# Moving one rotary sum of a local attention stage from VectorE to GpSimd

**Profiler page.** How to read it: one execution, slowest core, us unless ns; L and a number is a source line. 1 busy time by engine, 2 the same in 40 slices (tenths; PEclk the granted TensorE clock), 3 DMA queues, 4 the chain that set the end, 5 groups by cost and what they waited for, 6 DMA issues and landing times.

```text
span 2321.4 us, 91758 instructions
## 1 busy us (share of the span) xinstructions
PE 2180.2 (94%) x39684; PEld 1681.4 (72%) x39684; DVE 1928.7 (83%) x2638; ACT 1704.0 (73%) x3504; POOL 1247.7 (54%) x685
## 2 busy tenths in 40 slices
PE   4789999998599999999999999999999999999996
PEld 2233333332389888888888888888888888888885
DVE  7687877775588888888888888888888888888887
ACT  3445667667278788788887887887887887887885
POOL 4601001000467667667676666776676776676771
PEclk8899999999699999999999999999999999999998
DMA  5401203001011112111121112111121111211111
GB/s 133 58 2 17 28 2 43 2 2 47 10 35 35 30 44 68 33 35 35 48 62 35 31 34 62 51 35 33 32 62 51 34 33 33 70 43 32 33 34 31
DMA packets 69736, 89.23 MB, mean 38 GB/s; under 512 B 23638, under 2 KB 38484, under 8 KB 69316
## 3 DMA queue, kind: packets, MB, share of 16 engines
q1 hardware_dynamic: 63191, 73.42, 12.2%
q0 software_dynamic: 6064, 9.92, 3.3%
q10 hardware_dynamic: 79, 0.02, 0.0%
HBM read 28.56 MB, written 4.39 MB: 14 GB/s over the span
## 4 chain that ended last, share of the span: by engine, by line
PE 45%; DVE 39%; issue 11%; ACT 2%; POOL 1%; DMA 1%; DVEq 0%; ACTq 0%; POOLq 0%; SPq 0%
PE bank L1127 7%; PE bank L1110 7%; PE bank L1134 5%; PE bank L1017 5%; PE bank L977 5%; PE bank L999 4%; DVE arena L1532 4%; DVE arena L1462 4%; DVE arena L1501 4%; DVE arena L1469 4%; DVE arena L1551 3%; DVE arena L1482 3%; PE bank L1090 3%; DVE arena L1522 3%; DVE arena L1348 3%
## 5 line engine op out<-in xcount | busy, mean ns | idle before, releaser
L721 POOL TENSOR_TENSOR arena<-arena 128x1024 f32<-128x1024 f32 x192 | 537.9, 2801 | 170.4 <-ACT arena L833 170.4
L789 ACT ACTIVATE arena<-bank 128x512 f32<-128x512 f32 (+3 forms) x640 | 317.7, 550 | 200.0 <-PE bank L999 121.4
L1110 PE MATMUL bank<-ident,arena 128*128 128x128 f32 x3072 | 427.4, 278 | 22.2 <-DVE arena L1482 8.4
L858 ACT ACTIVATE arena<-bank 128x512 f32<-128x512 f32 x768 | 415.0, 601 | 7.2 <-PE bank L1110 5.8
L1348 DVE TENSOR_REDUCE arena<-bank 128x1 f32<-128x1024 f32 (+7 forms) x384 | 335.6, 908 | 91.8 <-PE bank L980 53.6
L1110 PEld LDWEIGHTS bank<-ident,arena 128*128 128x128 f32 x3072 | 338.3, 141 | 74.3 <-DVE arena L1501 29.7
L833 ACT ACTIVATE arena<-bank 128x1024 f32<-128x1024 f32 x192 | 195.5, 1018 | 258.7 <-PE bank L1090 257.7
L1090 PE MATMUL bank<-wqk,arena 128*128 128x256 f32 (+1 forms) x1776 | 377.6, 358 | 3.4 <-DVE arena L1440 2.1
L742 POOL TENSOR_TENSOR arena<-arena 128x1024 f32<-128x1024 f32 x96 | 182.7, 1903 | 350.1 <-ACT arena L833 350.1
L1469 DVE TENSOR_REDUCE arena<-arena 128x16 f32<-128x1024 f32 x192 | 233.3, 1215 | 158.0 <-POOL arena L727 156.8
L1090 PEld LDWEIGHTS bank<-wqk,arena 128*128 128x128 f32 x1776 | 301.0, 191 | 42.8 <-DVE arena L1440 2.4
(11 more groups left out here) (164 smaller groups left out, 3702.3 us busy)
## 6 DMA issues: line engine op xcount, KB each, us to landing
arena<-arena SPq DMA_DIRECT2D x768, 64.0 KB, 2.0
arena<-qk_parts POOLq DMA_DIRECT2D x54, 128.0 KB, 9.2
wqk<-in_L_ffn_Wqkv SPq DMA_DIRECT2D x12, 512.0 KB, 4.6
qk_parts<-arena SPq DMA_DIRECT2D x24, 128.0 KB, 2.7
wv<-in_L_ffn_Wqkv SPq DMA_DIRECT2D x6, 512.0 KB, 4.2
wo<-in_L_ffn_Wo SPq DMA_DIRECT2D x6, 512.0 KB, 4.0
w<-in_L_ffn_W SPq DMA_DIRECT2D x6, 341.0 KB, 3.5
w<-in_L_ffn_W SPq DMA_DIRECT2D x6, 128.0 KB
```

The costliest lines, as they stand in the source:

```text
L721: gp.tensor_tensor(rots[:, s], raw_qk[:, s], tab(l, t, s, 1).to_broadcast([P, H, DH]), ALU.mult).then_inc(done, 1)
L789: act.activation(ring[:, u % 8, lo:QC], bank[:, 4 + u % 3, lo:QC], ACT.Exp, scale=SCALE1).then_inc(exp_done, 1)
L858: act.activation(dst, bank[:, src + b, :].rearrange("p (k t) -> p k t", k=4), ACT.Copy).then_inc(done, 1)
L1110: last = pe.transpose(bank[:, out + b, P * (i % 4):P * (i % 4) + P], src[:, i].rearrange("p h d -> p (h d)"), ident[:, :])
```

**Timings so far.**

| what | value |
| --- | --- |
| median of 3 runs | 2326.79 us (2321.97 to 2327.99) |
| profiled execution, time | 2323.24 us |
| its span | 2321.4 us |
| mean granted TensorE clock | 0.978 |
| PE busy | 2180.2 us (94%) |
| DVE (VectorE) busy | 1928.7 us (83%) |
| ACT (ScalarE) busy | 1704.0 us (73%) |
| POOL (GpSimd) busy | 1247.7 us (54%) |
| chain of waits | PE 45%, DVE 39%, issue 11% |

**Computes.**

```python
q = l2norm(q) * qs
k = l2norm(k) * ksc
...
q = q * cos * scale + rotate_half(q) * sin * scale
inv = 1.0 / scale
k = k * cos * inv + rotate_half(k) * sin * inv
out = local_attention(q, k, v)
```

**Patch.** GpSimd adds k's two terms behind its sine of k; VectorE's sum at the end of its iteration goes.

```diff
@@ GpSimd @@
                     gp.tensor_tensor(sq, raw_qk[:, 1], raw_qk[:, 1], ALU.mult).then_inc(k_sq, 1)
                     sine(1, k_copied, k_rot, k_sin)
+                    gp.wait_ge(k_cos, n + 1)
+                    gp.wait_ge(k_sin, n + 1)
+                    gp.tensor_tensor(halves(qkr[:, 1]), halves(qkr[:, 1]), halves(rots[:, 1])[:, :, ::-1, :], ALU.add).then_inc(k_rot, 1)
@@ VectorE @@
-                def rotated(s, cosined, sined, done):
-
-                    ve.wait_ge(cosined, n + 1)
-                    ve.wait_ge(sined, n + 1)
-                    halves = lambda v: v.rearrange("p h (u f) -> p h u f", u=2)
-                    ve.tensor_tensor(halves(qkr[:, s]), halves(qkr[:, s]), halves(rots[:, s])[:, :, ::-1, :], ALU.add).then_inc(done, 1)
...
-                if on(n, 0):
-                    rotated(1, k_cos, k_sin, k_rot)
```

**After the run.** New time over old: 1.1642, so slower.

| | before | after |
| --- | --- | --- |
| median | 2324.42 us (2321.97 to 2327.99, 4 runs) | 2703.53 us (2702.3 to 2720.09, 4 runs) |
| ratio | | 1.1642, 95% interval 1.1616 to 1.1669 |
| mean granted TensorE clock | 0.978 | 0.939 |

The kernel became 379 us slower, or 379 / 96 = 3.9 us for each tile. About 1 us a tile had been forecast.

A forecast was written before the change was run, and what follows sets the result against it. No single engine was taken to bound the local stage, but a loop through TensorE, GpSimd and VectorE; 96 tiles x 0.95 us = 91 us on 2326.8 gave about 2416 us, range 2386 to 2438.

The forecast's parts named there:

- The loop: Local stage: k's scaling starts 1.0 us later behind GpSimd's sum; TensorE's fixed order regains nothing, costing 0.95 us a tile.
- The step that failed: GpSimd's sine of q, beside VectorE's scaling of k, is slower (2.88 us against 2.39); q's squares' 0.9 us delay stays hidden.
- The other side: VectorE, 83% busy, truly limits; GpSimd's sum fills idle time, gaining up to 0.6 us a tile, to 2270 us; faster 0.06.

**Why the prediction was wrong.**

Measured were 2703.5 us against 2324.4 before, 379 us more; forecast were about 91 us more. The main cause of the measured loss is a collision of VectorE's scaling of k with GpSimd's next operation, the sine of q. GpSimd starts its sine 0.08 us before VectorE starts the scaling, and the scaling takes 3.35 us in place of 1.18. With the scaling given a clear run by a single wait on GpSimd, the changed kernel took 2430.0 us instead of 2703.5; with GpSimd put back by six tiny fills and no wait, so that VectorE starts first, it took 2430.4.

- **The loop.** The prediction said that VectorE's sum of k was made as soon as its sine was there, that the sum's longer time on GpSimd would thus fall whole on the scaling behind it, and that the loop closes through TensorE's fixed order, the next projection of k and its copy, so that nothing is regained. This held: the scaling starts 7.89 us after the start of k's copy, in place of 6.75, and with the collision taken out the kernel was 105 us slower than before, 1.09 us a tile. Forecast were 0.95 a tile and 91 us (which on 2326.8 give 2418 us, not the 2416 of the prediction). The copy is still released by TensorE's projection and GpSimd's squares by the copy, as the prediction had it; that nothing else closes the loop was not tested apart.
- **The step that failed.** The prediction had the scaling and the sine of q start together behind GpSimd's new sum, and said that the sine, running beside the scaling, is slower, with its delay of 0.9 us hidden. It took over from the kernel before which of the two pays. In the tile that it read there the scaling had started 0.55 us first, and the sine was the one to be stretched; in most tiles the sine was only 0.11 us behind or less, so the order was a close one. After the change, both are released by one event, the end of GpSimd's sum. GpSimd's own next instruction starts 0.08 us before VectorE's, which waits for that event. So the scaling pays, and it pays the whole of its neighbour, because it gets nothing done until the sine has ended: with the 1.89 us squares as its neighbour it took 2.90 us, with the 2.34 us sine 3.35. On VectorE those 2.17 us a tile lie on the path; the scalings' busy time rose from 230.4 us to 432.2 over the run, by 202 us.
- **What the step brought with it.** TensorE's wait before k's transposes became 3.12 us, and behind it, in some tiles, the granted clock fell, in one to 0.57 over 4 us; over the stage it was 0.95, where it had been 1.00. This term was missing in the prediction. The later start and the longer scaling make 3.31 us a tile, 318 us, and the other 61 us are put down to the clock, because every longer tile of the stretch that was looked at (29 of 55) had a lower one and no other tile did. With the collision taken out the clock was 1.00 again. That the fall comes from the long wait was not tested apart from the collision.
- **The other side.** The idea that VectorE is the true limit and gains from a shorter program had nothing in it: the freed time became 2.1 us of waiting for GpSimd's sum.

The Trainium skill, in "SBUF — State Buffer", section "Who interferes with whom", says that a VectorE instruction with two inputs in SBUF contends with a GpSimd one that reads SBUF, and that "Issue order, not op shape, decides who blocks." These traces agree: the scaling, with both inputs in SBUF, took 3.35 us when it started 0.08 us second and 1.23 us when it started 0.13 us first. VectorE's operations with an input in PSUM or only one input kept their length beside GpSimd: the normalising of the attention result took 1.21 us beside GpSimd's squares of q, and the sum of squares 1.20 us beside GpSimd's sum of q.

**What to carry to other kernels.**

Where an operation moves from one engine to another, look at what its new engine does next, and at who is woken by its end: here the engine's own next instruction started 0.08 us before the one on the engine that waited, and as the two exclude each other, the one on the critical path lost. Between VectorE operations with two SBUF inputs and GpSimd operations that read SBUF, decide the order by a wait rather than leave it to 0.1 us; the kernel before had the right order with nothing that kept it so, and the wait cost it nothing (2325.5 us against 2325.1). A duration measured in one order of starts doesn't hold for the other.

**What the runs showed of the hardware.**

- A pair of operations that overlap cost 2.17 us on one engine or 1.0 us on the other, by an order of starts that less than 0.2 us turns round: the sine 0.04 us first, with one fill ahead of it, 2723 us for the whole kernel; the scaling 0.13 us first, with six, 2430 us. Where the sine was recorded only 0.01 us first, in 3 tiles of the kernel before, the scaling still took its 1.18 us and the sine up to 3.43.
- The one that loses gets nothing done in the meantime: the scaling took 3.35 us behind a neighbour of 2.34 us and 2.90 behind one of 1.89. Its row in the profile shows it as busy, not as waiting: VectorE's busy time rose by 98 us while it lost 96 operations.
- A wait of TensorE of 3.12 us was followed in one tile by a granted clock of 0.57 over 4 us. In the tile before it there was no such fall: after a wait of 3.06 us, eight transposes took 1.09 us twice over. With GpSimd's squares of q put ahead of its sine these waits were 2.69 us at most, and the clock over 1200 to 2400 us was still 0.96; with the scaling given a clear run they were 1.02 us at most, and it was 1.00.
